# The first tile of a mixture-of-experts stage: weight transfers started from the router's block, token columns copied by ScalarE, VectorE and GpSimd instead of by DMA

## The chip, the core and the metric

The kernel runs on one core of a Trainium2 chip. The core has a matrix engine (TensorE, PE in the rows), VectorE (DVE), ScalarE (ACT), GpSimd (POOL) and SyncE (SP), which here only issues DMAs; "SPq" or "POOLq" in a row is the instruction queue of that engine, "PEld" the weight loads of TensorE. The metric is the device time of one execution in microseconds (us), as the median of several runs.

## What is computed

Three residual blocks over 128 batches of 32 tokens with 256 features. The change sits in the third one, a routed feed-forward layer:

```
pooled = x.mean(axis=1)                       # one row per batch
h = tanh(pooled @ W1 + b1); logits = h @ W2 + b2
probs = softmax(logits); top_p, top_i = top_k(probs, 3)   # 8 experts
w = top_p / top_p.sum(), spread over the experts
for e in range(8):
    z = gelu(layernorm(x) @ Wa[e]) @ Wb[e]    # 256 -> 1024 -> 256
    zone_outputs += z * w[:, e]
return x + zone_outputs
```

The first two blocks are a cross-attention and a retention layer; each has its own stage ahead of the router.

## The kernel before

The program is a chain of blocks, one after another: attention, retention, router, experts, finish. At the end of a block all five engines meet in a barrier, and each then branches into its part of the next one.

The **router** computes, on TensorE and VectorE, which batches go to which expert. Its result is `plan`, a table of two rows: for each of 440 slots the batch in it and the expert that it belongs to. The last instruction on VectorE writes `plan` (line 973). ScalarE afterwards copies the slots' weights to `slot_w` (line 878).

The **experts** block runs over 32 tiles: 23 of 16 slots (`SLOTS`), then 9 of 8 slots (`UNIT`). A slot is one batch, 32 columns of tokens. For each tile SyncE (function `load`, lines 1032 to 1043) reads from `plan` into registers one expert number and 16 (or 8) batch numbers, waits until the tile before has been split (`x_lo`), issues one DMA for each slot, which copies the 66 columns of that batch from `xnT` into `cols`, both in SBUF, and then four DMAs of 512 KB each that fetch the expert's weights from HBM into `raw_a` and `raw_b` (two halves each, "quarters" in the code). For the products TensorE needs each operand as a rounded part and a remainder: ScalarE makes the rounded part (`x_hi`, `wa_hi`, `wb_hi`), VectorE subtracts it from the original (`x_lo`, `wa_lo`, `wb_lo`). TensorE starts a tile when `x_lo` and both halves of `wa_lo` are there; within a tile it takes eight chunks `fc`, with an `up` product into a bank of PSUM, a gelu on ScalarE (`h_hi`, and `bank` in place), the remainder `h_lo` on VectorE, and a `down` product two chunks later. The preparation of tile i+1 (`x_part`, `w_part`) is written between the chunks of tile i. The first tile has no tile before it, and its preparation stands alone. GpSimd adds the results to `acc`.

What sets the order around the change is each engine's own program order and semaphores: on SyncE the 16 column DMAs stand ahead of the four weight DMAs, and all of them behind the barrier of the router's block.

Of the kernel before, what the change touches and what calls it, by code (L numbers as in the profile page):

```python
# [8 lines left out]
ALU = mybir.AluOpType  # L9
# [792 lines left out]

def router(nc, new, m, psum):

# [30 lines left out]
    job_ready, mean_copied, h_done, hid_ready, lg_done, nmx_ready, ex_ready, picked_ready, pos_done, \  # L835
        hot_ready, wide_ready, w_done, col_done, w_copied, v = (
            sem("o_" + n) for n in ("job_ready", "mean_copied", "h_done", "hid_ready", "lg_done", "nmx_ready", "ex_ready",
                                    "picked_ready", "pos_done", "hot_ready", "wide_ready", "w_done", "col_done",
                                    "w_copied", "steps"))

    with nc.Block() as block:
# [38 lines left out]
        @block.vector  # L880
        def _(dve):
# [82 lines left out]
            for k in range(TOP):  # L964
# [7 lines left out]
                                          op0=ALU.is_equal, op1=ALU.mult))  # L972
            done(dve.scalar_tensor_tensor(out=m.plan[:, :], in0=psCol, scalar=-1.0, in1=row2[:, :],
                                          op0=ALU.add, op1=ALU.add))


def experts(nc, new, m, psum, wa, wb):
    sb, sem = new.sb, new.sem
    N = SLOTS * T
    raw_a, raw_b = sb("raw_a", [P, DC, FF]), sb("raw_b", [P, FC, D])  # L980
    pair = lambda name, shape, n: [[sb(f"{name}{h}{i}", shape, F32R) for h in ("hi", "lo")] for i in range(n)]
    wa_s, wb_s = pair("wa_", [P, DC, FF], 2), pair("wb_", [P, FC, D], 2)
    cols = sb("cols", [P, SLOTS, KX])
    x_s = pair("x_", [P, DC, N], 2)
# [4 lines left out]

    w_in, w_lo = ([sem(f"e_{n}{quarter}") for quarter in range(4)] for n in ("w_in", "w_lo"))  # L990
    w_hi, x_in, x_hi, x_lo, z_ready, added = (
# [21 lines left out]

    def part_of(k, a, b):
        t = (a, b)[k // 2]
        half = t.shape[1] // 2
        return t[:, k % 2 * half:(k % 2 + 1) * half, :]

    def slot_of(i, n):
        return i * SLOTS if n == SLOTS else i * UNIT + BIG * (SLOTS - UNIT)  # L1020

    def batches(eng_type, tile, n):
        _, v = nc.values_load_multi_w_load_instructions(
            m.plan[0:1, ds(slot_of(tile, n), n)], engines=[eng_type], min_val=0, max_val=B + SLOTS - 1,
            skip_runtime_bounds_check_because="the router gives every slot a batch or one of the spare places behind them")
        return v

    with nc.Block() as block:  # L1028

        @block.sync  # L1030
        def _(sp):
            def load(i, n):
                e = sp.value_load(m.plan[1:2, ds(slot_of(i, n), 1)], min_val=0, max_val=E - 1)
                v = batches(mybir.EngineType.SP, i, n)
                wait_for(sp, x_lo, i)
                for j in range(n):
                    sp.dma_start(cols[:, j, :], m.xnT[:, ds(v[j] * KX, KX)]).then_inc(x_in, 16)
                for k in range(4):
                    w, chunks = ((wa, DC), (wb, FC))[k // 2]
                    rows = slice(k % 2 * chunks // 2 * P, (k % 2 + 1) * chunks // 2 * P)  # L1040
                    wait_for(sp, w_lo[k], i)
                    sp.dma_start(part_of(k, raw_a, raw_b), w[ds(e, 1), rows, :].rearrange("e (c p) f -> p (e c) f", p=P)) \
                        .then_inc(w_in[k], 16)

            load(0, SLOTS)
            with sp.Fori(1, BIG) as i:
# [5 lines left out]
        def _(act):  # L1052
            def x_part(t, q, n):
                wait_for(act, x_in, 16 * (slot_of(t, n) + n))
                act.activation(x_s[q][HI][:, :, 0:n * T].rearrange("p c (s t) -> p s c t", t=T),
# [61 lines left out]
        def _(pool):  # L1117
            def step(i, r, sizes):
                if is_in(i, 1, TILES):
                    t, q = i - 1, 1 - r  # L1120
                    v = batches(mybir.EngineType.Pool, t, sizes[0])
                    wait_for(pool, z_ready, t + 1)
# [134 lines left out]
def program(nc, x, context, x_wq, x_wkv, a_wq, a_wk, a_wv, w1, b1, w2, b2, wa, wb, out):  # L1257
    m = Shared()
    with ExitStack() as whole:
# [10 lines left out]
        with ExitStack() as rows:  # L1270
# [6 lines left out]
            with ExitStack() as own:  # L1277
                retention(nc, Room(nc, own, whole), m, psum)
        with ExitStack() as own:
            router(nc, Room(nc, own, whole), m, psum)  # L1280
        with ExitStack() as own:
            experts(nc, Room(nc, own, whole), m, psum, wa, wb)
        with ExitStack() as own:
# [27 lines left out]
```

## Time and profile before

| | |
|---|---|
| median of 3 runs | 1032.05 us (1031.64 to 1035.95) |
| the profiled execution: its time | 1031.78 us |
| its span (first to last instruction) | 1030.1 us |
| TensorE busy | 934.6 us, 91% of the span |
| VectorE, ScalarE, GpSimd busy | 602.5, 583.4, 292.8 us |
| DMA | 130.35 MB, 127 GB/s on average |

The profile is of one execution. Its rows give start times in microseconds from the span's start; "busy" leaves out the register, branch, semaphore and DMA-issuing instructions. "Clock" is the share of TensorE's full clock that was granted in a stretch.

### The profile page before, as it was taken

Reading aid. Unit: us, or ns where it says so; the run is one execution under the profiler, and the core shown is the slowest. Engines: PE = TensorE matmul, PEld = TensorE weight load, DVE = VectorE, ACT = ScalarE, POOL = GpSimd, SP = SyncE. Lnnn points to the kernel's source line nnn. Section 1 sums busy time; section 2 is a strip of 40 time slices with the busy share of each in tenths; the row PEclk is TensorE's granted clock in tenths of the full one; section 3 lists DMA queues with packets and bytes.
Section 4 is the critical chain, followed back from the end, with each engine's and each line's share of the span. In section 5 each row is a group of like instructions: output and inputs, shape, how many; then the busy total and the mean of one; then the engine's idle time right before and its main releaser. Section 6 shows DMA issues by size and latency. Waiting matters only on the chain. (4 is left out here: it accounts for less than half of the span.)

```text
span 1030.1 us, 19324 instructions
## 1 busy us (share of the span) xinstructions
PE 934.6 (91%) x5764; PEld 772.6 (75%) x5764; DVE 602.5 (58%) x1152; ACT 583.4 (57%) x1109; POOL 292.8 (28%) x663
## 2 busy tenths in 40 slices
PE   6899999999726517999999999999999999999995
PEld 5687787787525516888888888888888888899995
DVE  1466666666468635555555555555555555578772
ACT  3465665665324407556666556666555666677772
POOL 3122222222245100222332222233222233254440
PEclk9899999999867758999999999999999999999998
DMA  8754554452000016543333443333443334346734
GB/s 280 233 173 141 148 173 139 152 167 96 2 0 1 1 25 194 157 138 103 110 109 109 146 140 102 106 109 110 127 151 113 103 110 125 114 143 212 223 110 163
DMA packets 138020, 130.35 MB, mean 127 GB/s; under 512 B 66946, under 2 KB 113154, under 8 KB 137986
## 3 DMA queue, kind: packets, MB, share of 16 engines
q1 hardware_dynamic: 137986, 129.93, 40.5%
q8 instruction: 17, 0.28, 0.1%
q14 instruction: 17, 0.14, 0.0%
HBM read 110.82 MB, written 4.19 MB: 112 GB/s over the span
## 5 line engine op out<-in xcount | busy, mean ns | idle before, releaser
L1126 POOL TENSOR_TENSOR acc<-acc,z 128x64 f32 x440 | 192.4, 474 | 473.0 <-DVE z L1097 473.0
L1105 DVE TENSOR_TENSOR h_lo<-bank,h_hi 128x512 fp32r<-128x512 f32 (+1 forms) x256 | 157.5, 615 | 236.9 <-ACT bank L1070 236.5
L1069 ACT ACTIVATE h_hi<-bank 128x512 fp32r<-128x512 f32 (+1 forms) x256 | 137.6, 537 | 219.0 <-PE bank L1142 219.0
L1142 PE MATMUL bank<-x_hi,wa_hi 128*128 128x512 f32 (+1 forms) x512 | 186.6, 364 | 21.3 <-DVE wa_lo L1089 21.3
L1142 PE MATMUL bank<-x_lo,wa_hi 128*128 128x512 f32 (+1 forms) x512 | 186.3, 364 | 0.0
L1142 PE MATMUL bank<-x_hi,wa_lo 128*128 128x512 f32 (+1 forms) x512 | 186.2, 364 | 0.0
L1155 PE MATMUL pair<-h_hi,wb_hi 128*128 128x512 f32 (+1 forms) x512 | 144.2, 363 | 0.0
L1155 PE MATMUL pair<-h_hi,wb_lo 128*128 128x512 f32 (+1 forms) x512 | 144.2, 363 | 0.0
L1159 PE MATMUL pair<-h_lo,wb_hi 128*128 128x512 f32 (+1 forms) x512 | 144.1, 363 | 0.0
L1070 ACT ACTIVATE bank<-bank 128x512 f32<-128x512 f32 (+1 forms) x256 | 137.0, 535 | 0.0
L1142 PEld LDWEIGHTS bank<-x_hi,wa_hi 128*128 128x128 f32 x512 | 96.8, 189 | 38.2 <-issue 21.8
L1142 PEld LDWEIGHTS bank<-x_hi,wa_lo 128*128 128x128 f32 x512 | 96.8, 189 | 16.4
L1142 PEld LDWEIGHTS bank<-x_lo,wa_hi 128*128 128x128 f32 x512 | 96.9, 189 | 16.3
L1159 PEld LDWEIGHTS pair<-h_lo,wb_hi 128*128 128x128 f32 x512 | 91.4, 188 | 16.2
L1155 PEld LDWEIGHTS pair<-h_hi,wb_lo 128*128 128x128 f32 x512 | 91.4, 188 | 16.2
L1155 PEld LDWEIGHTS pair<-h_hi,wb_hi 128*128 128x128 f32 x512 | 91.3, 188 | 16.0
L1089 DVE TENSOR_TENSOR wa_lo<-raw_a,wa_hi 128x1024 fp32r<-128x1024 f32 x64 | 84.7, 1323 | 1.5 <-ACT wa_hi L1061 1.5
L1089 DVE TENSOR_TENSOR wb_lo<-raw_b,wb_hi 128x1024 fp32r<-128x1024 f32 x64 | 78.4, 1225 | 1.2 <-ACT wb_hi L1061 1.2
L66 PE MATMUL bank<-ident,acc 128*128 128x128 f32 x544 | 74.3, 283 | 4.2 <-PEq L1028 3.5
L397 ACT ACTIVATE xnT<-bank 128x512 f32<-128x512 f32 x96 | 54.0, 596 | 29.5 <-PE bank L66 29.5
L66 PEld LDWEIGHTS bank<-ident,acc 128*128 128x128 f32 x544 | 65.0, 147 | 5.5 <-issue 3.7
L1061 ACT ACTIVATE wa_hi<-raw_a 128x1024 fp32r<-128x1024 f32 x64 | 67.0, 1047 | 3.3 <-DMA raw_a<-in_L_ffn_Wa_dram 3.3
(208 smaller groups left out, 1148.7 us busy)
## 6 DMA issues: line engine op xcount, KB each, us to landing
acc<-in_ctx_dram SPq DMA_DIRECT2D x32, 1024.0 KB
raw_a<-in_L_ffn_Wa_dram SPq DMA_DIRECT2D x64, 512.0 KB, 4.0
raw_b<-in_L_ffn_Wb_dram SPq DMA_DIRECT2D x64, 512.0 KB, 5.7
cols<-xnT SPq DMA_DIRECT2D x440, 33.0 KB, 1.8
x_all<-in_x_dram SPq DMA_DIRECT2D x8, 512.0 KB, 6.8
xnT<-in_ctx_dram SPq DMA_DIRECT2D x32, 128.0 KB
out_dram<-res SPq DMA_DIRECT2D x8, 512.0 KB, 4.6
x_wkv<-in_L_xattn_Wkv_dram SPq DMA_DIRECT2D x1, 512.0 KB, 4.0
```

The costliest lines, as they stand in the source:

```text
L66: return pe.transpose(out, rows, identity)
L397: copy = lambda o, i: act.activation(o, i, ACT.Copy)
L1061: act.activation(part_of(k, wa_s[q][HI], wb_s[q][HI]), part_of(k, raw_a, raw_b), ACT.Copy).then_inc(w_hi, 1)
L1069: act.activation(h_s[fc % 4][HI][:, 0:sizes[1] * T], bank, ACT.Gelu_apprx_tanh).then_inc(h_hi[fc], 1)
L1070: act.activation(bank, bank, ACT.Gelu_apprx_tanh).then_inc(gelu_done[fc % 2], 1)
L1089: dve.tensor_tensor(part_of(k, wa_s[q][LO], wb_s[q][LO]), part_of(k, raw_a, raw_b), part_of(k, wa_s[q][HI], wb_s[q][HI]).bitcast(F32), ALU ...
L1105: dve.tensor_tensor(lo, psH[fc % 4][:, 0:w], hi.bitcast(F32), ALU.subtract).then_inc(h_lo[fc], 1)
L1126: last = pool.tensor_tensor(a, a, z[q][:, :, j * T:(j + 1) * T], ALU.add)
L1142: last = pe.matmul(psH[fc % 4][:, 0:w], wa_s[r][a][:, dc, fc * P:(fc + 1) * P], x_s[r][b][:, dc, 0:w], start=(n == 0), stop=(n == 5))
L1155: pe.matmul(psZ[r][:, dc, 0:w], wb_s[r][a][:, fc, dc * P:(dc + 1) * P], h_s[fc % 4][HI][:, 0:w], start=(fc == 0 and a == HI), stop=False)
L1159: last = pe.matmul(psZ[r][:, dc, 0:w], wb_s[r][HI][:, fc, dc * P:(dc + 1) * P], h_s[fc % 4][LO][:, 0:w], start=False, stop=(fc == FC - 1))
```

## The change

SyncE gets a part in the router's block: it waits for `plan` (a new semaphore `plan_ready`), reads the first tile's expert number and issues the first tile's four weight DMAs. ScalarE, VectorE and GpSimd get a part in the same block too: each waits for `plan_ready`, reads 5, 6 or 5 of the first tile's 16 batch numbers into registers, and copies these batches' 66 columns from `xnT` into `cols`. `raw_a`, `raw_b`, `cols` and the semaphores `w_in` are allocated around both blocks for that. In the experts block SyncE starts with tile 1; its order within a tile changes, since the expert number is now read in `load_weights`, between the column DMAs and the weight DMAs.

```diff
+def load_weights(sp, m, wa, wb, i, n, w_free):
+    e = sp.value_load(m.plan[1:2, ds(slot_of(i, n), 1)], min_val=0, max_val=E - 1)
+    for k in range(4):
+        w, chunks = ((wa, DC), (wb, FC))[k // 2]
+        rows = slice(k % 2 * chunks // 2 * P, (k % 2 + 1) * chunks // 2 * P)
+        w_free(k)
+        sp.dma_start(part_of(k, m.raw_a, m.raw_b), w[ds(e, 1), rows, :].rearrange("e (c p) f -> p (e c) f", p=P)) \
+            .then_inc(m.w_in[k], 16)
+
+FETCH = ((mybir.EngineType.Activation, 0, 5), (mybir.EngineType.DVE, 5, 6), (mybir.EngineType.Pool, 11, 5))
...
+    def first_tokens(copy, part):
+        eng_type, first, n = FETCH[part]
+        v = batches(nc, m, eng_type, first, n)
+        for j in range(n):
+            last = copy(m.cols[:, first + j, :], m.xnT[:, ds(v[j] * KX, KX)])
+        return last
...
             act.activation(ex[:, :], psLg, ACT.Exp, bias=nmx[:, :], accum_out=total[:, :]).then_inc(ex_ready, 1)
+            act.wait_ge(plan_ready, 1)
+            first_tokens(lambda o, i: act.activation(o, i, ACT.Copy), 0).then_inc(w_copied, 1)
             act.wait_ge(w_done, 1)
             act.activation(m.slot_w[:, :], psW, ACT.Copy).then_inc(w_copied, 1)
+
+        @block.gpsimd
+        def _(pool):
+            pool.wait_ge(plan_ready, 1)
+            first_tokens(pool.tensor_copy, 2).then_inc(w_copied, 1)
+
+        @block.sync
+        def _(sp):
+            sp.wait_ge(plan_ready, 1)
+            load_weights(sp, m, wa, wb, 0, SLOTS, lambda k: None)
...
-            done(dve.scalar_tensor_tensor(out=m.plan[:, :], in0=psCol, scalar=-1.0, in1=row2[:, :],
-                                          op0=ALU.add, op1=ALU.add))
+            dve.scalar_tensor_tensor(out=m.plan[:, :], in0=psCol, scalar=-1.0, in1=row2[:, :],
+                                     op0=ALU.add, op1=ALU.add).then_inc(plan_ready, 1)
+            dve.wait_ge(plan_ready, 1)
+            first_tokens(dve.tensor_copy, 1).then_inc(w_copied, 1)
...
             def load(i, n):
-                e = sp.value_load(m.plan[1:2, ds(slot_of(i, n), 1)], min_val=0, max_val=E - 1)
-                v = batches(mybir.EngineType.SP, i, n)
+                v = batches(nc, m, mybir.EngineType.SP, slot_of(i, n), n)
                 wait_for(sp, x_lo, i)
                 for j in range(n):
                     sp.dma_start(cols[:, j, :], m.xnT[:, ds(v[j] * KX, KX)]).then_inc(x_in, 16)
-                for k in range(4):
...
-            load(0, SLOTS)
+                load_weights(sp, m, wa, wb, i, n, lambda k: wait_for(sp, w_lo[k], i))
```

On SyncE, at the step from the router's block into the experts block, the program before reads (TENSOR_LOAD is a read from `plan` into registers, ISA a register operation; 16 column DMAs stand where the dots are):

```order
L1030 UNCONDITIONAL_BRANCH [waits barrier_Pool_Activation_PE_DVE_SP_release]
L1033 TENSOR_LOAD plan
L1033 ISA x2
L1023 TENSOR_LOAD plan
L1037 ISA
L1037 DMA cols<-xnT 128x66
...
L1042 DMA raw_a<-in_L_ffn_Wa_dram 128x1024
L1042 DMA raw_b<-in_L_ffn_Wb_dram 128x4x256 x2
L1046 UNCONDITIONAL_BRANCH
```

With the change the same stretch of SyncE, down to tile 1's weights, is (line 825 is in `load_weights`, line 810 in `batches`):

```order
L825 TENSOR_LOAD plan [waits o_plan_ready]
L825 ISA x2
L830 ISA
L830 DMA raw_a<-in_L_ffn_Wa_dram 128x1024
...
L830 DMA raw_b<-in_L_ffn_Wb_dram 128x4x256 x2
L885 UNCONDITIONAL_BRANCH
L1073 UNCONDITIONAL_BRANCH [waits barrier_Pool_Activation_PE_DVE_SP_release]
...
L810 TENSOR_LOAD plan
L1079 ISA [waits e_x_lo]
L1079 DMA cols<-xnT 128x66
...
L825 TENSOR_LOAD plan
```

The four weight DMAs of the first tile have moved ahead of the barrier, its column DMAs are gone, and from tile 1 on the read of the expert number has moved behind the column DMAs.

On ScalarE, at the same step, the program before reads:

```order
L876 ACTIVATE r_ex,r_total<-bank,r_nmx 128x8 [waits o_nmx_ready]
L878 ACTIVATE slot_w<-pair 128x440 [waits o_w_done]
L841 UNCONDITIONAL_BRANCH
L1051 UNCONDITIONAL_BRANCH [waits barrier_Pool_Activation_PE_DVE_SP_release]
L1055 ACTIVATE x_hi<-cols 128x16x2x32 [waits e_x_in]
L1061 ACTIVATE wa_hi<-raw_a 128x1024 [waits e_w_in0]
```

With the change (five copies in all, each behind a register operation, where the dots are):

```order
L920 ACTIVATE r_ex,r_total<-bank,r_nmx 128x8 [waits o_nmx_ready]
L810 TENSOR_LOAD plan [waits o_plan_ready]
L922 ISA
L922 ACTIVATE cols<-xnT 128x66
...
L924 ACTIVATE slot_w<-pair 128x440 [waits o_w_done]
L885 UNCONDITIONAL_BRANCH
L1087 UNCONDITIONAL_BRANCH [waits barrier_Pool_Activation_PE_DVE_SP_release]
L1091 ACTIVATE x_hi<-cols 128x16x2x32
```

The copies stand ahead of `slot_w`, and the split `x_hi` of the first tile no longer waits for a DMA. VectorE gets one such read and six copies behind its last instruction of the router, GpSimd one read and five copies.

## Rows read from the trace of the kernel before

**Rows 1.** Busy time by stretch; columns: stretch, length, engines (instructions), PEclk, DMA share, GB/s

```profile
371.00:392.00 21.00, 0.04 (x1) 0.00 (x0) 3.51 (x3) 3.71 (x4) 0.00 (x0) 0.50 0.42 125
392.00:395.50 3.50, 3.18 (x8) 2.57 (x9) 2.34 (x3) 3.07 (x3) 0.00 (x0) 0.50 0.43 98
395.50:420.00 24.50, 24.50 (x107) 19.89 (x106) 12.91 (x17) 16.63 (x27) 0.00 (x0) 1.00 0.57 174
420.00:880.00 460.00, 460.00 (x1981) 372.98 (x1980) 263.01 (x291) 280.14 (x434) 136.32 (x336) 1.00 0.39 119
```

**Rows 2.** Timeline, router's end to the first tile: start, length, engine, line, operation, [idle before]

```profile
369.78 0.60 DVE L973 SCALAR_TENSOR_TENSOR plan<-pair,row 2x440 int32<-2x440 f32 x1
371.08 0.54 ACT L878 ACTIVATE slot_w<-pair 128x440 f32<-128x440 f32 x1 [13.52 <-PE pair L865]
374.27 10.28 SPq L1037 DMA_DIRECT2D cols<-xnT  x16
384.76 0.97 SPq L1042 DMA_DIRECT2D raw_a<-in_L_ffn_Wa_dram  x2
...
386.95 1.23 DVE L1084 TENSOR_TENSOR x_lo<-cols,x_hi 128x1024 fp32r<-128x1024 f32 x1 [16.56 <-ACT x_hi L1055]
388.62 1.06 ACT L1061 ACTIVATE wa_hi<-raw_a 128x1024 fp32r<-128x1024 f32 x1 [1.71 <-DMA raw_a<-in_L_ffn_Wa_dram]
...
389.71 2.46 DVE L1089 TENSOR_TENSOR wa_lo<-raw_a,wa_hi 128x1024 fp32r<-128x1024 f32 x2 [1.54 <-ACT wa_hi L1061]
...
392.32 0.77 PE L1142 MATMUL bank<-x_hi,wa_hi 128*128 128x512 f32 x1 [21.27 <-DVE wa_lo L1089]
```

**Rows 3.** Reads of `plan` by line, first tile, third tile, all: min/median/max ns, first and last start

```profile
L1033 SPq TENSOR_LOAD <-plan x1: 485/485/485, 371.9 to 371.9; - x1
...
L1023 SPq TENSOR_LOAD <-plan x1: 1005/1005/1005, 373.1 to 373.1; - x1
...
L1033 SPq TENSOR_LOAD <-plan x1: 281/281/281, 417.4 to 417.4; - x1
...
L1023 SPq FUSED_REGOPS  x1: 37/37/37, 418.0 to 418.0; - x1
...
L1023 POOLq TENSOR_LOAD <-plan x32: 562/1057/1279, 371.8 to 1003.5; - x32
```

**Rows 4.** Transfers into `raw_a` between 420 and 880 us, issue to landing

```profile
DMA to landing us min/median/max: 3.3/3.9/5.2
```

**Rows 5.** Groups of small instructions: line, engine, operation, shape, count, busy us, mean ns

```profile
L1126 POOL TENSOR_TENSOR acc<-acc,z 128x64 f32 x440 | 192.4, 474 | 473.0 <-DVE z L1097 473.0
...
L738 ACT ACTIVATE xnT<-pair 128x264 f32 x8 | 3.1, 389 | 1.7 <-PE pair L707 1.5
...
L637 DVE SCALAR_TENSOR_TENSOR state<-state 128x60 f32<-128x60 f32 x1 | 0.2, 214 | 0.0
...
L600 POOL COPY spread<-ident 128x128 f32<-128x128 f32 x4 | 1.0, 292 | 4.2 <-SPq L595 4.2
```

**Rows 6.** Timeline of the retention stage, GpSimd and VectorE side by side

```profile
297.61 2.34 POOL L611 TENSOR_TENSOR ret_q<-ret_q,s_rows 128x1024 f32<-128x1024 f32 x1
297.75 2.21 DVE L675 SCALAR_TENSOR_TENSOR nmr<-bn,rstd 128x4 f32<-128x4 f32 x1 [1.67 <-POOL rstd L621]
```

**Rows 7.** Timeline of tile 0, while tile 1 is prepared

```profile
388.79 10.18 SPq L1037 DMA_DIRECT2D cols<-xnT  x16
...
403.69 1.06 ACT L1061 ACTIVATE wa_hi<-raw_a 128x1024 fp32r<-128x1024 f32 x1 [1.38 <-DMA raw_a<-in_L_ffn_Wa_dram]
...
405.75 0.69 DVE L1105 TENSOR_TENSOR h_lo<-bank,h_hi 128x512 fp32r<-128x512 f32 x1 [2.56 <-ACT bank L1070]
...
407.42 0.62 PE L1159 MATMUL pair<-h_lo,wb_hi 128*128 128x512 f32 x2
```

**Rows 8.** Timeline of a small tile: its weight DMAs and the first use

```profile
915.93 1.00 SPq L1042 DMA_DIRECT2D raw_a<-in_L_ffn_Wa_dram  x2
...
921.33 1.04 ACT L1061 ACTIVATE wa_hi<-raw_a 128x1024 fp32r<-128x1024 f32 x1
```

More of the change, by code:

```diff
@@ L799, in tables, with slot_of, batches, part_of @@
     m.load_router, m.build_tables = load, build
-def router(nc, new, m, psum):
+def slot_of(i, n):
+    return i * SLOTS if n == SLOTS else i * UNIT + BIG * (SLOTS - UNIT)
+def batches(nc, m, eng_type, first, n):
+    _, v = nc.values_load_multi_w_load_instructions(
+        m.plan[0:1, ds(first, n)], engines=[eng_type], min_val=0, max_val=B + SLOTS - 1,
+        skip_runtime_bounds_check_because="the router gives every slot a batch or one of the spare places behind them")
+    return v
+def part_of(k, a, b):
+    t = (a, b)[k // 2]
+    half = t.shape[1] // 2
+    return t[:, k % 2 * half:(k % 2 + 1) * half, :]
+def load_weights(sp, m, wa, wb, i, n, w_free):
[7 more added lines that the diff above has]
+FETCH = ((mybir.EngineType.Activation, 0, 5), (mybir.EngineType.DVE, 5, 6), (mybir.EngineType.Pool, 11, 5))
+assert sum(n for _, _, n in FETCH) == SLOTS
+def router(nc, new, m, psum, wa, wb):
     sb, sem = new.sb, new.sem
@@ L835, in router @@
     job_ready, mean_copied, h_done, hid_ready, lg_done, nmx_ready, ex_ready, picked_ready, pos_done, \
-        hot_ready, wide_ready, w_done, col_done, w_copied, v = (
+        hot_ready, wide_ready, w_done, col_done, w_copied, v, plan_ready = (
             sem("o_" + n) for n in ("job_ready", "mean_copied", "h_done", "hid_ready", "lg_done", "nmx_ready", "ex_ready",
                                     "picked_ready", "pos_done", "hot_ready", "wide_ready", "w_done", "col_done",
-                                    "w_copied", "steps"))
+                                    "w_copied", "steps", "plan_ready"))
+    m.w_in = [sem(f"e_w_in{quarter}") for quarter in range(4)]
+    def first_tokens(copy, part):
[4 more added lines that the diff above has]
+        return last
     with nc.Block() as block:
@@ L979, in experts @@
     N = SLOTS * T
-    raw_a, raw_b = sb("raw_a", [P, DC, FF]), sb("raw_b", [P, FC, D])
+    raw_a, raw_b, cols, w_in = m.raw_a, m.raw_b, m.cols, m.w_in
     pair = lambda name, shape, n: [[sb(f"{name}{h}{i}", shape, F32R) for h in ("hi", "lo")] for i in range(n)]
     wa_s, wb_s = pair("wa_", [P, DC, FF], 2), pair("wb_", [P, FC, D], 2)
-    cols = sb("cols", [P, SLOTS, KX])
     x_s = pair("x_", [P, DC, N], 2)
@@ L988, in experts @@
     HI, LO = 0, 1
-    w_in, w_lo = ([sem(f"e_{n}{quarter}") for quarter in range(4)] for n in ("w_in", "w_lo"))
+    w_lo = [sem(f"e_w_lo{quarter}") for quarter in range(4)]
     w_hi, x_in, x_hi, x_lo, z_ready, added = (
@@ L1012, in run @@
             one(i)
[L1014 to L1026, printed above, removed]
     with nc.Block() as block:
@@ L1037, in load @@
                     sp.dma_start(cols[:, j, :], m.xnT[:, ds(v[j] * KX, KX)]).then_inc(x_in, 16)
-                for k in range(4):
[L1039 to L1043, printed above, removed]
-            load(0, SLOTS)
+                load_weights(sp, m, wa, wb, i, n, lambda k: wait_for(sp, w_lo[k], i))
             with sp.Fori(1, BIG) as i:
@@ L1278, in program @@
                 retention(nc, Room(nc, own, whole), m, psum)
[L1279 to L1282, printed above, removed]
+        with ExitStack() as feed:
+            held = Room(nc, feed, whole)
+            m.raw_a, m.raw_b = held.sb("raw_a", [P, DC, FF]), held.sb("raw_b", [P, FC, D])
+            m.cols = held.sb("cols", [P, SLOTS, KX])
+            with ExitStack() as own:
+                router(nc, Room(nc, own, whole), m, psum, wa, wb)
+            with ExitStack() as own:
+                experts(nc, Room(nc, own, whole), m, psum, wa, wb)
         with ExitStack() as own:
```

4 lines of the change are left out of this document (2 added, 2 removed).

## The prediction

> **What bounds the kernel now.** I began with the busy times by stretch, to see where TensorE is full and where it stands idle. From 395.5 us on it is busy for 24.50 us of 24.50, and then for 460.00 of 460.00, at the full clock [rows 1]. Whatever the other engines do in the expert tiles, their time is hidden as long as TensorE doesn't run dry, and the end of the kernel moves with the moment at which the first expert matmul starts, microsecond for microsecond. In the 21 us ahead of it, from 371 to 392, TensorE works for 0.04 us, VectorE for 3.5 and ScalarE for 3.7, and GpSimd for none [rows 1]. So I read that hole next, in the timeline, for the chain that ends it. `plan` is complete at 369.78 + 0.60 = 370.38. `slot_w` ends at 371.62, which lets the barrier open; SyncE's first read of `plan` starts at 371.9 [rows 2, 3]. Then follow the 16 column DMAs, issued one by one for 10.28 us, and only at 384.76 the first half of `raw_a`. It is there at 388.62, when ScalarE begins `wa_hi` after waiting for a DMA; two `wa_lo` later, at 392.32, TensorE starts, released by VectorE's `wa_lo` [rows 2]. The tokens are ready earlier: `x_lo` ends at 386.95 + 1.23 = 388.18, before the first `wa_lo` begins at 389.71. So the last thing awaited is the weights, and what delays the weights is their place in SyncE's queue, behind the barrier and 16 DMAs.
>
> **The weights with the change.** SyncE is freed at 370.38 instead of behind the barrier; I allow 0.1 us for the wait to be seen, from the 0.26 us between the end of `slot_w` and the first read, which hold a whole barrier. What SyncE does before it can issue is bounded from both sides by the same code before. At the first tile it took 373.1 - 371.9 = 1.2 us from the read of the expert number to the next read; at a later tile 418.0 - 417.4 = 0.6 us [rows 3]. I take the slow one, since it is the same place in the program, with other engines reading `plan` in the same moment (GpSimd's reads took up to 1.279 us there). From the end of the second read, 373.1 + 1.005, to the first DMA at 374.27 lie 0.15 us more. The first weight DMA is then issued at 370.38 + 0.1 + 1.2 + 0.15 = 371.83 instead of 384.76: 12.9 us earlier, or 13.5 with the quick read. The other three follow at the distances they had.
>
> From issue to landing the first half took 388.62 - 384.76 = 3.86 us [rows 2]; the same transfers in the middle of the run took 3.3 to 5.2, median 3.9 [rows 4]. I keep 3.86, and 3.3 and 5.2 as ends. Of other transfers nothing is in flight then, before the last column DMAs were; I count no gain for that, the end of 3.3 holds it. For a DMA of this size the Trainium skill (DMA: Bandwidth & Descriptors, section on the anatomy of one DMA) gives a fixed part of about 2.0 us plus the bytes at 436 GB/s, fitted on another issuing path; worked out from it, 512 KB would land in an estimated 3.2 us, and the sum would be 0.7 us lower. The row measured here is longer, and stands.
>
> Behind the landing nothing changes: `wa_hi`, and two `wa_lo` on VectorE, as before. TensorE starts at 392.32 - 12.9 = 379.4 us, if the tokens are there.
>
> **The tokens with the change.** They must be split by the time the first `wa_lo` can begin, 389.71 - 12.9 = 376.8. A read of 5 or 6 numbers has no row on any engine. GpSimd's reads of 8 or 16 lie between 0.56 and 1.28 us [rows 3]; the reads then end between 371.0 and 371.8. A copy of 128x66 has no row either. On ScalarE I take 0.39 us, the row of 128x264, as the upper side; on VectorE 0.21, by 128x60; on GpSimd 0.29, by a plain copy of 128x128, to 0.47, by an addition of 128x64 with two inputs [rows 5]. Five copies on ScalarE take up to 1.95 us and `slot_w` 0.54: ScalarE is done between 373.5 and 374.3, GpSimd's five copies (up to 2.4) by 374.2, VectorE's six (1.3) by 373.1. SyncE has issued its fourth DMA near 373.8. The barrier, at 0.26 us, opens between 374.1 and 374.6. Then `x_hi` (1.06, as `wa_hi` of the same size) and `x_lo` (1.23) end between 376.4 and 376.9 [rows 2]. That is where the weights want them, 376.8. So the copies cost nothing, covered by the landing of the weights, but with hardly any margin: each microsecond by which they are later than this is a microsecond of the end.
>
> One row speaks against running VectorE and GpSimd on small copies at the same time: beside a GpSimd operation of 2.34 us, a 128x4 operation on VectorE, of the kind that takes some 0.2 alone [rows 5], was stretched to 2.21, and ended when the other ended [rows 6]. If the 11 copies on these two engines go one at a time, they take 5 x 0.29 + 6 x 0.21 = 2.7 us, end at 374.5 at the latest, and the barrier still opens within 0.2 us of the bounds above: at most 0.2 us. The Trainium skill (SBUF — State Buffer, section "Who interferes with whom") states this as a rule: one pair of SBUF ports is shared by the two, held for a whole instruction, and a plain copy on VectorE can take it. By the rule the time would be up to 0.2 us higher, as by the row.
>
> **What is late next.** Tile 1. Its column DMAs wait for `x_lo` of tile 0. They began 392.32 - 388.79 = 3.5 us ahead of TensorE's start [rows 2, 7]; now they begin at some 376.7, 2.7 ahead, so they are 0.8 us later by TensorE's clock. The read of the expert number now stands between them and the weights, which adds the 0.6 us of a later tile. Tile 1's first `wa_hi` already waited 1.38 us for its DMA, at 403.69, and the gelu and `h_lo` behind it on ScalarE and VectorE ended at 405.75 + 0.69 = 406.44, while TensorE wanted this `h_lo` at 407.42 [rows 7]. The slack is 1.0 us, the delay 1.4: TensorE stands for about 0.4 us. The bounds are 0 (a quicker landing) and 1.4 (a slack that is taken elsewhere).
>
> In the other tiles the extra 0.6 us on SyncE has cover. A small tile, the tightest kind, issues `raw_a` at 915.93 and uses it at 921.33, 5.4 us later [rows 8]; by the median landing of 3.9 [rows 4] 1.5 are spare. I count nothing there; without that cover it is 0.6 us for each of some 8 tiles.
>
> TensorE starts at half clock: 8 matmuls stand in the first 3.5 us, 107 in the 24.5 after them, 0.40 against 0.23 us each [rows 1]. This start-up costs 8 x 0.17 = 1.4 us. TensorE will have idled for some 8 us instead of 21, at the low level of 0.50 as before [rows 1], so I expect the same cost. The bounds are none of it, or twice.
>
> **The sum.** 12.9 - 0.4 = 12.5 us. The profiled execution took 1031.78 us (its span is 1030.1, with 1.7 around it, which the change doesn't touch), so the forecast is 1031.78 - 12.5 = 1019.3 us. The median before, 1032.05, is 0.3 us from the profiled execution.
>
> **The rivals.**
>
> The tokens set the start. VectorE and GpSimd hold each other up at every copy, or a copy from a place that a register gives costs more than the rows of fixed places. For it: VectorE's 2.21 us where 0.2 would do [rows 6], and a margin of nearly nothing. It decides from 0.5 us a copy on GpSimd. At 1 us a copy the five end at 371.8 + 5.0 = 376.8, `x_lo` 0.26 + 1.06 + 1.23 later at 379.4, both `wa_lo` (2.46) at 381.9, TensorE starts at 382.0, and the time is 1021.9; at 2.2 us a copy, the longest that a row gives to a small operation, the start is at 388.0 and the time 1027.9. Against it: what stretched that row was one long operation of the other engine, and here both sides are short.
>
> The small tiles run dry by the read that moved. For: 1.5 us spare at the median landing is little, and at 5.2 nothing is spare. At worst 8 x 0.6 = 4.8, 1024.1 us. Against it: the wait for TensorE's release allows a tile to make up for it, and only the tail of the landings is that long.
>
> Slower than before: TensorE's clock stays low. Its place is the first tiles; at the low level each microsecond costs 1 - 0.23/0.40 = 0.43 us of work, and it decides from 12.5/0.43 = 29 us of additional low clock on. With 37 us of it, 1.5 tiles, the time is 1019.3 + 15.9 = 1035.2. For it: the idle stretch that precedes was at 0.50 throughout. Against it: once matmuls ran, the level rose within 3.5 us and held for hundreds.
>
> The change does not do what it says: SyncE, or an engine that reads `plan` by itself for the first time, stalls for some 10 us behind the new wait, in a form that no row shows, and the start stays near 391: 1031 us. Nothing in the profile points to it.
>
> **How the numbers follow.** Weights set the start: 0.68, 1019.3, with its own range from 1017.0 to 1021.3. Tokens set it, mostly up to 1022.5, at the far end 1027.9: 0.16. Small tiles late: 0.09. Low clock: 0.03. No effect: 0.04. The low end of the range, 1017.0, takes the quick read (0.6), the landing at 3.3 (0.5), no stall in tile 0 (0.4) and part of the start-up's 1.4. The high end, 1022.5, takes the landing at 5.2 (1.3) and twice the start-up (1.4), 1022.0, and the tokens' rival up to 1.1 us a copy. About 0.5%, 5 us, is what a measurement of this kernel can tell from no change. All cases but the last two and the far end of the tokens' are faster by more than that: 0.92; within it 0.06, no effect and the shorter low clock among them; slower 0.02.
>
> **What would show it.** Right: SyncE's first weight DMA near 371.8, ScalarE's first `wa_hi` near 375.7 and waiting for a DMA, the first expert matmul near 379.4, released by `wa_lo`, and one short wait of TensorE in tile 0. Wrong: a first `wa_lo` that waits for `x_lo`, copies on GpSimd beyond 0.5 us, waits of TensorE in the small tiles, or a low clock long after the first matmuls.

## The result, and the profile after

| | before | with the change |
|---|---|---|
| median | 1032.17 us (on the chip that both ran on) | 1007.45 us (1005.09 to 1009.77, 4 runs) |
| the profiled execution | 1031.78 us, span 1030.1 | 1009.77 us, span 1008.1 |

The ratio is 0.9753, 95% interval 0.972 to 0.9785: faster, as forecast, but by 24.7 us where 12.5 were expected. The time lies 9.6 us under the low end of the range. About half of the gain came from the place that the prediction named, the hole ahead of the first expert matmul. The other half came from a place whose length the prediction had taken as fixed, the long stretch in which TensorE is full.

First the hole, in the timeline of the kernel after (start, length, engine, line, operation; rows are left out at the dots; it answers to [rows 2]):

```profile
370.15 0.60 DVE L1029 SCALAR_TENSOR_TENSOR plan<-pair,row 2x440 int32<-2x440 f32 x1
371.66 0.85 ACT L922 ACTIVATE cols<-xnT 128x66 f32 x5 [13.74 <-DVE plan L1029]
372.18 1.04 SPq L830 DMA_DIRECT2D raw_a<-in_L_ffn_Wa_dram  x2
372.35 0.95 POOL L882 COPY cols<-xnT 128x66 f32 x5 [24.50 <-PEq L885]
...
372.59 0.96 DVE L882 COPY cols<-xnT 128x66 f32 x6 [1.84 <-issue]
...
374.68 1.06 ACT L1091 ACTIVATE x_hi<-cols 128x1024 fp32r<-128x1024 f32 x1 [1.75 <-PEq L885]
375.64 1.04 ACT L1097 ACTIVATE wa_hi<-raw_a 128x1024 fp32r<-128x1024 f32 x1
375.77 1.23 DVE L1120 TENSOR_TENSOR x_lo<-cols,x_hi 128x1024 fp32r<-128x1024 f32 x1 [2.21 <-ACT x_hi L1091]
376.91 1.22 DVE L1125 TENSOR_TENSOR wa_lo<-raw_a,wa_hi 128x1024 fp32r<-128x1024 f32 x1
...
377.82 1.06 ACT L1097 ACTIVATE wa_hi<-raw_a 128x1024 fp32r<-128x1024 f32 x1 [1.14 <-DMA raw_a<-in_L_ffn_Wa_dram]
378.91 1.23 DVE L1125 TENSOR_TENSOR wa_lo<-raw_a,wa_hi 128x1024 fp32r<-128x1024 f32 x1 [0.79 <-ACT wa_hi L1097]
...
380.29 0.77 PE L1178 MATMUL bank<-x_hi,wa_hi 128*128 128x512 f32 x1 [8.88 <-DVE wa_lo L1125]
...
986.93 0.40 PE L1195 MATMUL pair<-h_lo,wb_hi 128*128 128x256 f32 x2
```

The transfer of the weights begins at 372.18, the tokens are split by 375.77 + 1.23 = 377.00, and ScalarE's second `wa_hi`, at 377.82, has waited for the second half of `raw_a`. That half is what TensorE's start hangs on now, through `wa_hi` and `wa_lo`. The first half cost no wait: its `wa_hi` stands right behind `x_hi` on ScalarE, and the first `wa_lo` right behind `x_lo` on VectorE. The start is at 380.29 instead of 392.32. Counted from the end of `plan` (370.75 here, 370.38 before) it came after 9.54 us instead of 21.94: 12.40 us less.

That is one execution of each. Seven of the experiments below leave the way to the start as the change made it (e2, e4 to e8 and e14). With them and the execution above, the start came 8.6 to 11.4 us behind `plan`. Nearly all of that scatter lies in the landing of the second half of `raw_a`, 4.1 to 6.9 us from its issue; the first weight DMA was issued 1.43 or 1.44 us behind `plan` in all eight. With the way of before (the profiled execution, e1, e3 and e13) the start came 21.8 to 22.0 us behind it.

The reads of `plan` had no row before for 5 or 6 numbers; now they have (min/median/max ns, first and last start):

```profile
L825 SPq TENSOR_LOAD <-plan x1: 478/478/478, 370.8 to 370.8; - x1
L810 ACTq TENSOR_LOAD <-plan x1: 754/754/754, 370.8 to 370.8; - x1
L810 POOLq TENSOR_LOAD <-plan x1: 1386/1386/1386, 370.8 to 370.8; - x1
L810 DVEq TENSOR_LOAD <-plan x1: 1660/1660/1660, 370.8 to 370.8; - x1
```

The two DMAs into `raw_a` of the first tile took 3.4 and 5.0 us to land:

```profile
DMA to landing us min/median/max: 3.4/4.2/5.0
```

Then the full stretch, by windows (stretch, length, busy time of PE, PEld, DVE, ACT and POOL with instructions, clock, DMA share, GB/s; to be held against [rows 1]):

```profile
371.00:380.00 9.00, 0.41 (x2) 0.00 (x0) 4.41 (x9) 4.33 (x9) 0.95 (x5) 0.69 0.71 231
380.00:385.50 5.50, 5.21 (x12) 4.18 (x13) 2.92 (x4) 4.49 (x5) 0.00 (x0) 0.50 0.32 74
385.50:410.00 24.50, 24.50 (x109) 20.26 (x108) 13.38 (x16) 16.28 (x26) 0.00 (x0) 0.99 0.62 190
410.00:850.00 440.00, 440.00 (x1943) 364.34 (x1942) 252.15 (x284) 274.37 (x426) 133.95 (x326) 1.00 0.40 121
```

TensorE is busy for 440.00 of 440.00 us at the full clock, as it was before: by share and clock the two kernels look alike. The counts differ. After, one matmul of 512 columns takes 440.00 / 1943 = 226.5 ns; before it took 460.00 / 1981 = 232.2 [rows 1]. A large tile has 3072 / 32 = 96 matmuls, so 23 of them are 2208 x 5.7 ns = 12.6 us shorter. The matmuls of 256 columns in the small tiles went the other way, from about 118.3 to 119.6 ns (rows at the end), which costs 864 x 1.3 = 1.1 us, and the stretch at half clock (0.50, which is 1.2 of 2.4 GHz) was longer, which costs about 1.2 us in this pair of executions. From the first expert matmul to the last one that is some 10.3 us. The rows agree: 986.93 - 380.29 = 606.64 after, and 1009.31 - 392.32 = 616.99 before, whose last pair stands here:

```profile
1009.31 0.40 PE L1159 MATMUL pair<-h_lo,wb_hi 128*128 128x256 f32 x2
```

So of the 22.0 us between the two profiled executions 12.40 lie ahead of the first expert matmul and 10.35 behind it; two differences of some 0.4 us, ahead of the end of `plan` and in the tail, go the other way.

Why would the pace of a matmul change? The change also allocates `cols` earlier, around both blocks. `cols` takes 16 x 66 x 4 = 4224 bytes per partition. It stood between the weight tiles and the tiles of `x`, `h` and `z`; now it stands ahead of the weight tiles. The eight weight tiles (8192 bytes each) have moved up by 4224 bytes and `x`, `h` and `z` have stayed. The distance from `wa_hi` to `x_hi`, 65536 + 4224 bytes before, is 65536 now. All weight tiles, token tiles and the slices of them that a matmul reads lie at multiples of 512 bytes from one another, so the remainder of that distance by 512 went from 128 to 0 for every pair of weights and streamed columns that a product takes.

### The profile page after: what moved, and what is told of

It is laid out like the page before. It is cut to its first block and busy times, and to the rows that moved or that the text cites. A ratio compares the mean times of both kernels' runs of the same rounds, so it can differ in the third digit from the quotient of the medians.

```text
span 1008.1 us, 19345 instructions
## 1 busy us (share of the span) xinstructions
PE 925.4 (92%) x5764; PEld 774.1 (77%) x5764; DVE 598.1 (59%) x1158; ACT 584.4 (58%) x1114; POOL 295.8 (29%) x668
## 5 line engine op out<-in xcount | busy, mean ns | idle before, releaser
L1125 DVE TENSOR_TENSOR wa_lo<-raw_a,wa_hi 128x1024 fp32r<-128x1024 f32 x64 | 79.2, 1238 | 0.8 <-ACT wa_hi L1097 0.8
```

The costliest lines, as they stand in the source:

```text
L1125: dve.tensor_tensor(part_of(k, wa_s[q][LO], wb_s[q][LO]), part_of(k, raw_a, raw_b), part_of(k, wa_s[q][HI], wb_s[q][HI]).bitcast(F32), ALU ...
```

## The experiments

Two theories were tested. **Placement**: the pace hangs on that distance, and the early start is worth the predicted 12.5 us by itself. **Code**: the pace changed because instructions were moved, whatever the addresses.

**One part alone, both ways.** The kernel before with nothing changed but the place of `cols`, and the changed kernel with the weights back at their old addresses.

```diff
# e1_before_cols_first (kernel before)
+    cols = sb("cols", [P, SLOTS, KX])
     wa_s, wb_s = pair("wa_", [P, DC, FF], 2), pair("wb_", [P, FC, D], 2)
-    cols = sb("cols", [P, SLOTS, KX])
# e2_after_cols_behind (changed kernel: wa_s, wb_s are allocated ahead of m.cols)
```

Expected of the first: 

> The kernel before, with one edit: cols is allocated ahead of the eight weight tiles (wa, wb) instead of behind them, so that these weight tiles lie 4224 bytes a partition higher, where the change puts them; x, h, z and all code stay. Placement theory (the long gain of the change comes from where the weight tiles lie in SBUF relative to the operands that stream against them): in the full stretch of the large tiles TensorE starts a matmul every 0.227 us as after the change, instead of 0.232; some 13 us less, about 1019 us. Rival, code theory (the new order of SyncE's reads and DMAs, or the earlier start, changed the pace): the pace stays at 0.232 and the time at 1032 us.

Expected of the second: 

> The changed kernel, with its weight tiles and cols back at the addresses of before (the weight tiles are allocated ahead of cols, around both blocks); all code stays. Placement theory: the pace of the large tiles falls back to 0.232 us a matmul, the first expert matmul still starts near 380, and the time is 1007.5 + 13 = about 1020 us, close to the 1019.3 that was forecast. Code theory: the pace stays at 0.227 and the time at 1007 us.

Measured: 1020.04 us (ratio 0.9888, 0.9846 to 0.9929) and 1020.26 us (0.9895, 0.9853 to 0.9937), beside 1031.88 of before on that chip. First the window of the kernel before as it was (columns as above):

```profile
430.00:850.00 420.00, 420.00 (x1809) 340.55 (x1808) 238.51 (x264) 254.21 (x395) 119.51 (x297) 1.00 0.39 119
```

The window of the kernel before with `cols` moved:

```profile
430.00:850.00 420.00, 420.00 (x1854) 347.97 (x1854) 239.22 (x270) 260.18 (x405) 124.67 (x304) 1.00 0.41 124
```

And of the changed kernel with `cols` behind the weights:

```profile
430.00:850.00 420.00, 420.00 (x1809) 340.94 (x1808) 240.07 (x265) 255.12 (x396) 123.38 (x304) 1.00 0.39 118
```

Moving `cols` alone gives the quick pace (1854 matmuls in 420 us); the moved code alone keeps the slow one (1809, the very number of before in that window). The rows agree with the counts: from the first expert matmul to the last pair it is 997.52 - 390.83 = 606.69 us with `cols` moved alone and 997.97 - 379.80 = 618.17 with the code alone, beside 606.64 of the whole change and 616.99 of before. So the code theory is out. By the times the first is worth 11.8 us and the second 11.6, each known to some 4 us either way; the sum, 23.5, is about the whole 24.7. The second run is also the kernel that the prediction spoke of: 1020.3 us, against 1019.3.

**Addresses or distance.** Here all tiles concerned were moved together by 128 bytes, in both kernels: `sb("gap", [P, 32])` ahead of `raw_a` in the one (e3, the kernel before), ahead of the weights in the other (e4, the changed kernel).

Expected: 

> The kernel before, with all tiles of the experts' block 128 bytes higher, so that the weight tiles keep their distance to x and h, while each now starts at the remainder of 256 that it has in the changed kernel. If the distance between weights and streamed operands decides: pace 0.232 us and 1032 us, as before. If the weight tiles' own address decides: pace 0.227 and about 1019 us. Code theory: 1032 us.

And: 

> The changed kernel, with the weight tiles and everything behind them 128 bytes higher: same distance between weights and x or h as in the changed kernel, but every one at another remainder of 256 than there. If the distance decides: pace 0.227 us and about 1007 us. If the weight tiles' own address decides: pace 0.232 and about 1020 us. Code theory: 1007 us.

Measured: 1027.94 us, 1802 matmuls in the window, still slow; 1010.0 us, 1855 matmuls, still quick. A shift of weights and operands together leaves each kernel at its pace, so the address of a tile by itself doesn't decide. The 7 matmuls that the first has less than before stay unexplained. In the second the operands also moved against `raw_a`, `raw_b` and `cols`, which the DMAs write, and the pace stayed.

**Which distances.** Two gaps between the weights and `x` of the changed kernel, and a third distance with the weights at their old addresses (allocated ahead of `cols`, as in e2).

```diff
     wa_s, wb_s = pair("wa_", [P, DC, FF], 2), pair("wb_", [P, FC, D], 2)
+    sb("gap", [P, 16])      # e5_gap64; [P, 64] in e6_gap256; [P, 96] behind cols in e7
     x_s = pair("x_", [P, DC, N], 2)
```

Expected: 

> The changed kernel with 64 bytes per partition left free between the weight tiles and x, so x, h and z lie 64 bytes further from the weights. If the distance between the weights and the streamed operand has to be a multiple of 256 or of 512 bytes for the quick pace, the large tiles run at about 232 ns per 512-column matmul (1811 of them between 430 and 850 us) and the time is near 1020 us. If only a distance of 128 bytes is bad, they run at 226.7 (1853) and the time is near 1009.

And: 

> The changed kernel with 256 bytes left free between the weight tiles and x. If multiples of 256 bytes are good: 226.7 ns, 1853 matmuls between 430 and 850 us, time near 1009 us. If it has to be a multiple of 512: about 232 ns, 1811 matmuls, near 1020. A value between the two would say that the pace falls off in steps.

And: 

> The changed kernel with cols behind the weights (the weights at their old addresses, which gave 232.4 ns) and 384 bytes left free behind cols, so the distance from the weights to x and h is 65536 + 4608 bytes: a multiple of 512, but not of 1024, 2048 or 4096. Distance theory with 512: the quick pace comes back at the old addresses, 226.7 ns, 1853 matmuls between 430 and 850 us, time near 1009 us. If the distance has to be a multiple of 1024 or more, or if the order of the tiles decides: about 232 ns, 1811 matmuls, near 1020.

| remainder of the distance by 512 | kernel | matmuls in 430 to 850 | time, us |
|---|---|---|---|
| 128 | before | 1809 | 1029.85 |
| 64 | e5_gap64 | 1836 | 1012.17 |
| 256 | e6_gap256 | 1854 | 1004.31 |
| 0 (65536 + 4608 bytes) | e7_cols_behind_gap384 | 1854 | 1007.16 |
| 0 (65536 bytes) | changed kernel | 1855 | 1007.45 (median) |

The times but the last are of one execution each, where the changed kernel's four differ by up to 4.7 us; the count of before is from another execution than its time. The counts are the evidence. Remainders of 0 and 256 are quick, 128 is the slowest, and 64 lies between, which neither of the expected outcomes had. The third run, quick again with the weights at their old addresses, shows once more that the distance counts and not the address.

**One kind of product** (e8). In the changed kernel, 128 bytes lie free between the `wa` and the `wb` tiles: only the distance of the up products changes.

Expected: 

> The changed kernel with 128 bytes left free between the wa tiles and the wb tiles: the distance from wa to x becomes 65536 + 128 bytes, that from wb to h stays a multiple of 512. If the distance of each pair of operands decides for its own products, the up products take about 232.4 ns and the down products 226.7, 229.5 on average: 1830 matmuls between 430 and 850 us, time near 1015 us. Rival: the clash is between the tiles of one kind that all products share (the hi and lo tiles among themselves, or cols), and both kinds keep 226.7 ns, 1853 matmuls, near 1009 us; or one misplaced pair slows all, 1811 and 1020.

Measured: 1823 matmuls, between quick and slow, where 1830 were expected. By groups between 430 and 850 us (operands, shapes, count, busy us, mean ns of one):

```profile
L1180 PE MATMUL bank<-x_hi,wa_hi 128*128 128x512 f32 x303 | 120.7, 398 | 0.0
...
L1197 PE MATMUL pair<-h_lo,wb_hi 128*128 128x512 f32 x304 | 94.6, 392 | 0.0
...
L1193 PE MATMUL pair<-h_hi,wb_lo 128*128 128x512 f32 x304 | 93.6, 389 | 0.0
```

All groups of the changed kernel have 389 ns, as this one in the same window:

```profile
L1178 PE MATMUL bank<-x_hi,wa_hi 128*128 128x512 f32 x309 | 120.2, 389 | 0.0
```

The up products pay most (392 to 398), and of the down products the pair that stands between two others of its kind, `h_hi` with `wb_lo`, pays nothing; those that border on up products pay 2 to 3 ns. The time, 1019.34, was above the 1015 expected; its first matmul came at 383.2, with the second half of `raw_a` 6.9 us on its way.

**Who clashes.** In both kernels the tiles in the two loops were run with nearly all the work of ScalarE, VectorE and GpSimd left out (e13 is the kernel before, e14 the changed one).

```diff
-                act.activation(part_of(k, wa_s[q][HI], wb_s[q][HI]), part_of(k, raw_a, raw_b), ACT.Copy)
+                cut = slice(0, None if isinstance(t, int) else 8)
+                act.activation(part_of(k, wa_s[q][HI], wb_s[q][HI])[:, :, cut], part_of(k, raw_a, raw_b)[:, :, cut], ACT.Copy)
```

and so on for `wa_lo`, the gelu, `h_lo` (8 columns), and `x_hi`, `x_lo`, `z` and `acc` (one slot).

Expected: 

> The kernel before, in which the tiles inside the two loops leave out nearly all the work of the other engines: ScalarE, VectorE and GpSimd do the same instructions on 8 columns, or on one slot, instead of the whole tile, so the weights, tokens and gelu results of earlier tiles are used again, and TensorE and the transfers keep all of theirs. If the slow pace is a clash between TensorE's own two reads of SBUF (the weights that it loads and the columns that it streams), it stays at about 232.4 ns: 1809 matmuls between 430 and 850 us. If it is a clash with what the other engines write or read, it falls to 226.7 or below: 1853 or more.

And: 

> The changed kernel with the same work of the other engines left out. If TensorE's own two reads decide, nothing changes against the changed kernel: 226.7 ns, 1855 matmuls between 430 and 850 us. If the other engines cost TensorE anything, the pace falls below that.

The window of the kernel before, with that work left out:

```profile
430.00:850.00 420.00, 420.00 (x1810) 340.50 (x1809) 45.26 (x266) 49.79 (x397) 6.11 (x19) 1.00 0.39 119
```

And of the changed kernel, with that work left out:

```profile
430.00:850.00 420.00, 420.00 (x1855) 347.77 (x1854) 43.23 (x272) 49.09 (x408) 6.43 (x20) 1.00 0.40 121
```

VectorE works for 45 us there instead of some 240, ScalarE for 50 instead of some 255, and both paces stay to the last matmul (1030.88 and 1009.15 us). So it is not the work of the other engines on the same tiles. The transfers ran on in both, but the traces of the two full kernels speak against them as well. By start times between 430 and 850 us, 574 matmuls of the kernel before had no DMA packet in flight until the next one started and were followed by it after 232.3 ns on average; for the 667 with more than 12 packets in flight it was 232.4. With the change it was 226.7 ns both for 542 without a packet and for 729 with more than 12. (Start times give some 0.2 ns more than the counts above, which take in the matmuls cut by the window's edges.) What is left to clash are TensorE's own two reads, the weights that it loads and the columns that it streams; that is concluded by leaving out the others, and no run shows the clash itself.

**The two halves of the move.** The early weights without the early tokens (e9), and the other way round (e10). The first drops the three `first_tokens` and lets SyncE issue the 16 column DMAs of tile 0 in the experts block; the second moves tile 0's `load_weights` back there.

Expected: 

> The changed kernel with only half of the move: the weight DMAs of the first tile stay in the router's block, but its 16 columns are copied again by SyncE's column DMAs behind the barrier, as before. The placement of the changed kernel is kept (226.7 ns). If the place of the weights in the queue was what held the start, as the prediction read it, TensorE starts near 380 to 383 and the time is near 1007 to 1010 us. Rival: the 16 column DMAs by themselves hold the start. SyncE reads the batch numbers at some 374.5, issues for 10.3 us until 385.9, x_lo ends 3.6 us later at 389.5, both wa_lo stand behind it on VectorE, and TensorE starts near 392.1, as before the change: 11.8 us later than now, 1019.3 us.

And: 

> The changed kernel with the other half of the move: the three engines copy the columns in the router's block, and SyncE begins the weight DMAs only behind the barrier. Placement as in the changed kernel (226.7 ns). The barrier opens at some 373.3, the first weight DMA is issued near 374.1 instead of 372.18, and all that hangs on it, TensorE's start too, comes 1.9 us later: start near 382.2, time near 1009.4 us. Rival: if the early issue from the router's block was worth most of the gain, the start is near 390 and the time near 1017.

Measured: 1021.51 and 1013.47 us. The timeline of the first:

```profile
372.38 1.08 SPq L830 DMA_DIRECT2D raw_a<-in_L_ffn_Wa_dram  x2
...
376.07 24.24 SPq L1070 DMA_DIRECT2D cols<-xnT  x32
...
387.71 1.06 ACT L1086 ACTIVATE x_hi<-cols 128x1024 fp32r<-128x1024 f32 x1 [15.92 <-DMA cols<-xnT]
...
392.44 0.76 PE L1173 MATMUL bank<-x_hi,wa_hi 128*128 128x512 f32 x1 [21.22 <-DVE wa_lo L1120]
```

And of the second:

```profile
370.58 0.60 DVE L1024 SCALAR_TENSOR_TENSOR plan<-pair,row 2x440 int32<-2x440 f32 x1
...
375.68 0.91 SPq L830 DMA_DIRECT2D raw_a<-in_L_ffn_Wa_dram  x2
...
384.06 0.77 PE L1174 MATMUL bank<-x_hi,wa_hi 128*128 128x512 f32 x1 [12.23 <-DVE wa_lo L1121]
```

With early weights alone TensorE starts 21.50 us behind `plan` (which ended at 370.94 there), 0.4 less than before: the rival was right, the 16 column DMAs hold the start by themselves. With early tokens alone it starts 384.06 - 371.18 = 12.88 behind it, 9.1 less. The early issue of the weights adds the last 3.3 us against the changed kernel's profiled execution, not the 1.9 expected. SyncE's first DMA came 375.68 - 371.18 = 4.50 us behind `plan`, where 374.1 - 370.75 = 3.35 was expected, since the barrier opened later than I had it. These are one execution each, and the landings scatter as told above; the issue alone is 4.50 - 1.43 = 3.07 us later.

**TensorE kept at work.** Two questions: whether the half clock at the start can be saved (e11), and whether the two DMAs into `raw_b` slow the second half of `raw_a` (e12).

```diff
             last.then_inc(w_done, 1)
+            for n in range(10):
+                pe.matmul(psum[0][:, 0:NSLOT], wide[0][0][:, :], hot[0][:, :], start=True, stop=True)
...
+            for n in range(4):
+                pe.matmul(psH[3][:, :], m.ones[:, :], m.xnT[:, 0:N], start=True, stop=True)
             run(pe, step)
# e12_warm_raw_b_later, besides: quarters 2 and 3 from the experts block
+            load_weights(sp, m, wa, wb, 0, SLOTS, lambda k: wait_for(sp, w_in[1], 16), (2, 3))
             with sp.Fori(1, BIG) as i:
```

Expected: 

> The changed kernel with TensorE kept at work before its first expert matmul: 10 further matmuls of 128x440 behind the last one of the router (their result goes to a bank that nobody reads), and 4 plain fp32 ones of 128x512 at the head of the experts block. If it is the idle stretch that leaves TensorE at half clock for its first 5.5 us, the granted clock is 1.00 from 380.3 on, some 23 matmuls stand in 380.0 to 385.5 instead of 12, and the time is 2.4 us less: 1005.0. Rival: the level falls again in the wait for the weights, or the extra matmuls overrun the start: no gain, 1007.4 or up to 3 us more.

And: 

> As the run with TensorE kept at work, and the two DMAs into raw_b are issued only when the second half of raw_a has landed, from the experts block. If the later transfers slow that half (5.05 us against 3.40 for the first), it lands near 376.8 instead of 377.8, TensorE starts near 379.1 instead of 380.3 and the time is 1.2 us less than in that run, about 1003.8. The barrier opens about 1 us earlier too, since SyncE issues two DMAs fewer ahead of it. Rival: transfers are served in order, so the second half lands at 377.8 anyway, the start stays and wb comes later: no gain, or a wait of TensorE ahead of the first down product.

Measured: 1010.12 us (ratio 0.9772, 0.9749 to 0.9796) and 1013.04 us (0.9812, 0.9793 to 0.983), beside 1032.28 of before: neither is shown to beat the changed kernel's 0.9753, and the second is behind it. The windows of the first:

```profile
380.00:382.00 2.00, 0.00 (x0) 0.00 (x0) 0.51 (x1) 1.06 (x1) 0.00 (x0) 1.00 0.96 305
382.00:384.00 2.00, 1.14 (x4) 0.99 (x5) 1.59 (x2) 1.62 (x2) 0.00 (x0) 0.87 0.47 110
384.00:386.00 2.00, 2.00 (x6) 1.54 (x6) 1.57 (x2) 1.97 (x3) 0.00 (x0) 0.50 0.24 51
386.00:388.00 2.00, 2.00 (x9) 1.60 (x8) 0.69 (x1) 1.41 (x4) 0.00 (x0) 0.78 0.27 58
```

The extra work did raise the granted clock to 1.00, and it was still there while TensorE stood for 3.1 us before the start at 382.86. It fell to 0.50 half a microsecond behind the start, for some 3.3 us. So most of the expected 2.4 us was not won, and that execution's weights landed late (4.1 and 6.2 us from issue). How long the half clock lasts at the start differs anyhow, without the extra work: 3.0 to 6.0 us over the profiled executions of both kernels and their variants that start at it. In the second run the level stayed at 1.00 through the start, but new waits took the place of the low clock. TensorE's, in the timeline:

```profile
377.77 0.47 PE L1181 MATMUL bank<-x_hi,wa_hi 128*128 128x512 f32 x1 [2.44 <-DVE wa_lo L1128]
384.02 0.70 PE L1194 MATMUL pair<-h_hi,wb_hi 128*128 128x512 f32 x2 [1.89 <-ACT h_hi L1108]
391.81 0.73 PE L1194 MATMUL pair<-h_hi,wb_hi 128*128 128x512 f32 x2 [1.83 <-ACT h_hi L1108]
```

And ScalarE's:

```profile
379.35 1.06 ACT L1100 ACTIVATE wb_hi<-raw_b 128x1024 fp32r<-128x1024 f32 x1 [2.99 <-DMA raw_b<-in_L_ffn_Wb_dram]
390.21 1.06 ACT L1094 ACTIVATE x_hi<-cols 128x1024 fp32r<-128x1024 f32 x1 [4.85 <-DMA cols<-xnT]
```

ScalarE waits for `raw_b`, and `h_hi` stands behind that wait in its program; SyncE was held too: tile 1's column DMAs began 377.77 - 368.47 = 9.3 us behind `plan`, where it was 377.14 - 370.75 = 6.4, and a second `h_hi` stands behind these columns. The second half of `raw_a` landed 4.8 us after its issue, with nothing of `raw_b` in flight; 5.0 in the changed kernel's execution, with it. So it lands later than the first half (3.3 us there) without the later transfers too. Whether they cause the landings of up to 6.9 us is not shown.

## Why the prediction was wrong

The step that failed is in its first part: "the end of the kernel moves with the moment at which the first expert matmul starts, microsecond for microsecond". That holds only if the stretch behind the start keeps its length, and the sum put the change of that length at nothing without a reason. I took TensorE's pace there as given, read the diff for instructions alone, and passed over the allocation that it also moves. The pace of the large tiles changed by 2.5%, worth 12.6 - 1.1 = 11.5 us in the sum of large and small tiles; the move of `cols` alone measured 11.8. No rival held this, and the range took no term for it. The sentence ahead of it, that the other engines' time is hidden in the expert tiles, held: with most of their work left out, the paces stayed.

The other steps, by the same order:

- **The weights.** SyncE's first DMA came 1.43 us behind `plan`; the forecast had 1.45, which was right. The first half landed after 3.4 us, not 3.86. For that the estimate from the Trainium skill (DMA: Bandwidth & Descriptors, section on the anatomy of one DMA), 3.2 us, was the nearer one, which the prediction set aside; the second half at 5.0 agrees with neither.
- **Behind the landing nothing changes.** It did: before, the start hung on the first half's landing and two `wa_lo` in a row; now it hangs on the second half, for which ScalarE waits 1.14 us. In the profiled execution that made the start 0.5 us later than the forecast, counted from `plan` (9.54 against 379.4 - 370.38 = 9.02); over the eight executions it lies between 0.5 earlier and 2.4 later. The sign "`wa_hi` waiting for a DMA" came with the second half and not with the first.
- **The tokens.** `x_lo` ended 6.25 us behind `plan`, within the forecast's 6.0 to 6.5. The copies were cheaper than taken on GpSimd (0.24 us, not 0.29 to 0.47) and ScalarE (0.25, not 0.39) and about as taken on VectorE (0.23, not 0.21), the reads dearer (1.39 and 1.66 us, where up to 1.28 was taken). VectorE's six and GpSimd's five copies ran at the same time, from 372.35 to 373.55, where 2.7 us was the price for one at a time; neither that price nor the rule that the prediction names beside it came up.
- **"What delays the weights is their place in SyncE's queue."** True, but the weights were not the only thing that came last. The run with early weights alone gains 0.4 us of start: without the copies the change would have been worth next to nothing at that place.
- **Late next.** TensorE's wait in tile 0 (0.4 us) did not come: it has no wait in the expert tiles but the one for the start. Tile 1's first weight DMA was issued 388.33 - 380.29 = 8.04 us behind TensorE's start, 1.2 later than before (399.16 - 392.32 = 6.84), near the 1.4 reckoned. But its first half was in use 4.00 us from issue instead of 4.53, so the delay shrank to 0.7 us, within the slack of 1.0 that the prediction read. The longer stretch at half clock gives tile 1 more time besides.
- **The start at half clock** cost more, not the same: 12 matmuls in 5.21 us of work, 5.21 - 12 x 0.227 = 2.5 us, against 3.18 - 8 x 0.232 = 1.3 [rows 1]. It is within the bound of twice. It can't be laid to the change: the kernel before with `cols` moved (e1) stood at half clock for 5.7 us, e6 for 3.5.

The sum of the move, measured alone (e2), is 11.6 us, by its interval 6.5 to 15.2, where 12.5 were forecast. The mechanism of that half stands in the main, both parts of the move being needed for it. That the size is so near is in part luck: a start 0.5 us later and a dearer start-up on the one side, the wait in tile 0 that did not come on the other, and landings that scatter by more than any of these.

On the pace, the Trainium skill (TensorE: Matmul & The Clock Gate, section "Step-by-step: what each phase is for") says that TensorE has two independent SBUF read ports, and that loading the next tile's weights takes no read bandwidth from the running matmul. The counts here don't fit reads that are wholly independent: with the other engines nearly idle, 1810 matmuls or 1855 stand in the same 420 us, by the distance between the tiles of the two reads, and the measurement decides. That TensorE doesn't wait for the other engines' use of SBUF, as the Trainium skill has it (SBUF — State Buffer, section "Who interferes with whom"), these two runs bear out: the pace is the same with and without their work.

## What to carry to other kernels

When a diff moves an allocation, work out which tiles change their distance to which others, and count the instructions in a stretch that is full before and after: a busy share of 1.00 says nothing of the pace. Where two late inputs meet at one start, the gain belongs to neither alone; price each move with the other one undone. And a change that brings more than its sum is as much a miss as one that brings less: test its parts alone.

## What was not expected of the hardware

- A matmul of 512 columns, with a weight load of its own, came every 226.5 ns where weights and streamed operand lay a multiple of 512 bytes apart or 256 beyond one, every 228.8 at 64 beyond, and every 232.2 to 233.1 at 128. Other remainders were not run.
- With 256 columns the order is another: in the 80 us from 905 on, 669 matmuls at the multiple of 512, 676 at 128 bytes beyond and 682 at 64, so 119.6, 118.3 and 117.3 ns. A large tile's best distance is not a small one's. The windows of the changed kernel, of it with `cols` behind the weights, and with the gap of 64 bytes:

```profile
905.00:985.00 80.00, 80.00 (x669) 80.00 (x668) 59.41 (x94) 60.30 (x141) 33.76 (x56) 1.00 0.54 174
```

```profile
905.00:985.00 80.00, 80.00 (x676) 80.00 (x676) 64.09 (x100) 64.88 (x148) 40.56 (x67) 1.00 0.64 205
```

```profile
905.00:985.00 80.00, 80.00 (x682) 80.00 (x681) 62.33 (x98) 62.73 (x146) 37.03 (x61) 1.00 0.55 177
```

- Why the distance counts is open. The runs show that it does, and that neither the other engines' work nor the transfers bring it about; that the two reads of TensorE clash, and how, no run shows.
